# Two heads' results added into one 32-row slot of PSUM, in attentions with 16-wide heads

## The diff under test

The values get two forms in a slot of 32: an even head's channels lie in its columns 0 to 15 with zeros behind, an odd head's in columns 16 to 31 with zeros ahead. The products of two heads add into the same 32 rows of PSUM (start with the even head, stop with the odd one), so eight heads fill one tile of 128 rows. The transposes of the reciprocals, the copy to recT, the product into oT and the product with wo shrink from two tiles to one, and the loaded wo and the folded one are half as large. In the first attention the marks product, which took 3 rows, now takes all 128; the rows behind the third are zero.

```diff
@@ attention_phase; the same edits stand in routed_attention_phase
-        v = sb("v", [P, 2, NH, row])
+        v = sb("v", [P, 2, NH // 2, 4, HD])
-        recs = sb("recs", [P, 2, NH, row])
-        recT = sb("recT", [128, tiles * P])
-        oT = sb("oT", [128, tiles * P])
+        recs = sb("recs", [P, 2, NH, HD])
+        recT = sb("recT", [128, P])
+        oT = sb("oT", [128, P])
...
-        o_at = obank[:, 0:tiles * P]
-        z_at = obank[:, tiles * P:2 * tiles * P] if 2 * tiles * P <= 512 else m.quad_bank[:, 3, 0:tiles * P]
+        o_at, z_at = obank[:, 0:P], obank[:, P:2 * P]
...
-                    pe.matmul(qkbank[r][:, 0:4 * P], m.image_rows[0:TB, :], m.image_marks[0:TB, :], start=True, stop=False,
+                    pe.matmul(qkbank[r][:, 0:4 * P], m.image_rows, m.image_marks, start=True, stop=False,
...
-                    for tile in range(tiles):
-                        o = oT[:, tile * P:(tile + 1) * P]
-                        if ending == "channels":
-                            mm = pe.matmul(xbank[:, 0:P], wo[:, tile, :], o, start=(tile == 0), stop=(tile == tiles - 1))
-                        else:
-                            mm = pe.matmul(xbank[0:P, 0:D], o, wo[:, tile, :], start=(tile == 0), stop=(tile == tiles - 1))
-                    mm.then_inc(y_psum, 1)
+                    if ending == "channels":
+                        pe.matmul(xbank[:, 0:P], wo[:, :], oT[:, :], start=True, stop=True).then_inc(y_psum, 1)
+                    else:
+                        pe.matmul(xbank[0:P, 0:D], oT[:, :], wo[:, :], start=True, stop=True).then_inc(y_psum, 1)
...
-                    for tile in range(tiles):
-                        pe.transpose(z_at[:, tile * P:(tile + 1) * P],
-                                     recs[:, par, tile * heads_tile:(tile + 1) * heads_tile, :].rearrange("p n c -> p (n c)"),
-                                     m.ident[0:P, 0:P])
+                    pe.transpose(z_at, recs[:, par, :, :].rearrange("p n c -> p (n c)"), m.ident[0:P, 0:P])
                     pe.wait_ge(pt_ready, g * 2 + 2)
                     pe.wait_ge(v_ready, g + 1)
-                    for tile in range(tiles):
-                        for r in range(heads_tile):
-                            h = tile * heads_tile + r
-                            mm = pe.matmul(o_at[row * r:row * (r + 1), tile * P:(tile + 1) * P], v[:, par, h, :],
-                                           pT[:, par, head_at.index(h), :], start=True, stop=True)
+                    for s in range(2):
+                        for j in range(NH // 2):
+                            mm = pe.matmul(o_at[SLOT * j:SLOT * (j + 1), :], v[:, par, j, 2 * s:2 * s + 2, :].rearrange("p a c -> p (a c)"),
+                                           pT[:, par, head_at.index(2 * j + s), :], start=(s == 0), stop=(s == 1), skip_group_check=True)
...
-                    act.activation(v[:, q, :, 0:hd], xbank[0:P, 0:NH * hd].rearrange("p (n c) -> p n c", n=NH),
+                    act.activation(v[:, q, :, 0:4:3, :], xbank[0:P, 0:NH * hd].rearrange("p (j s c) -> p j s c", s=2, c=HD),
                                    ACT.Copy).then_inc(v_ready, 1)
...
-                                    .broadcast_to([P, tiles, heads_tile, row])).then_inc(recs_ready, 1)
+                                    .broadcast_to([P, tiles, heads_tile, HD])).then_inc(recs_ready, 1)
...
@@ Fold, tensor: wo of the second attention, one tile in place of two
-        for tile in range(2):
-            for c in range(4):
+        for c in range(4):
...
@@ routed_attention_phase, sync: the load of each group's wo
-                load(j - 3, wo, io[name + "_wo"], wo_loaded, y_psum, 256)
+                load(j - 3, wo, io[name + "_wo"], wo_loaded, y_psum, 128)
```

More of the change, by code:

```diff
@@ L233, in __init__ @@
         self.wqk = ctx.enter_context(nc.sbuf_tensor("a2_wqk", [128, 1, 512], F32))
-        self.wo = ctx.enter_context(nc.sbuf_tensor("a2_wo", [128, 2, D], F32))
-        self.f_in = m.YT[:, 0:128 + 256 + 256 + 4 * 256 + 4 * 128]
+        self.wo = ctx.enter_context(nc.sbuf_tensor("a2_wo", [128, D], F32))
+        self.f_in = m.YT[:, 0:128 + 256 + 256 + 4 * 128 + 4 * 128]
     def begin(self, sem):
@@ L246, in tensor @@
         pe.matmul(self.m.bank[0][:, 0:256], self.f_in[:, 0:128], self.f_in[:, 128:384], start=True, stop=True).then_inc(self.psum, 1)
-        for tile in range(2):
-            for c in range(4):
-                mm = pe.matmul(self.m.bank[1][:, tile * 128:(tile + 1) * 128],
-                               self.f_in[:, 640 + c * 256 + tile * 128:640 + c * 256 + (tile + 1) * 128],
-                               self.f_in[:, 1664 + c * 128:1664 + (c + 1) * 128], start=(c == 0), stop=(c == 3))
+        for c in range(4):
+            mm = pe.matmul(self.m.bank[1][:, 0:D], self.f_in[:, 640 + c * 128:640 + (c + 1) * 128],
+                           self.f_in[:, 1152 + c * 128:1152 + (c + 1) * 128], start=(c == 0), stop=(c == 3))
         mm.then_inc(self.psum, 1)
@@ L257, in scalar @@
         act.wait_ge(self.psum, 2)
-        act.activation(self.wo[:, :, :].rearrange("p t d -> p (t d)"), self.m.bank[1][:, 0:2 * D], ACT.Copy).then_inc(self.copied, 1)
+        act.activation(self.wo[:, :], self.m.bank[1][:, 0:D], ACT.Copy).then_inc(self.copied, 1)
     def piece(self, pool, k):
@@ L698, in attention_phase @@
         wv = sb("wv", [128, 1, NH * hd]) if w.wv is not None else None
-        wo = sb("wo", [128, tiles, D]) if not w.fold else w.fold.wo
+        wo = sb("wo", [128, D]) if not w.fold else w.fold.wo
         bn6 = sb("bn6", [P, 2, 6])
@@ L751, in _ @@
                 sp.dma_start(wqk[:, :, :], w.wqk).then_inc(w_loaded, 16)
-                sp.dma_start(wo[:, :, :], w.wo).then_inc(w_loaded, 16)
+                sp.dma_start(wo[:, :], w.wo).then_inc(w_loaded, 16)
             if w.wv is not None:
@@ L1015, in _ @@
         def _(dve):
-            if row > hd:
-                dve.memset(v[:, :, :, hd:row].rearrange("p a n c -> p (a n) c"), 0.0)
+            dve.memset(v[:, :, :, 1:3, :].rearrange("p u j a c -> p (u j) (a c)"), 0.0)
             dve.drain().then_inc(pads_set, 1)
@@ L2800, in routed_attention_phase @@
         wv = sb("wv", [128, 2, NH * HD])
-        wo = sb("wo", [128, 2, tiles * D])
+        wo = sb("wo", [128, 2, D])
         x = sb("x", [P, 2, 2, D])
@@ L2805, in routed_attention_phase @@
         qk = sb("qk", [128, 2, 2 * tiles, P])
-        v = sb("v", [P, 2, NH, SLOT])
+        v = sb("v", [P, 2, NH // 2, 4, HD])
         mx = sb("mx", [P, NH])
@@ L2812, in routed_attention_phase @@
         rec = sb("rec", [P, NH])
-        recs = sb("recs", [P, 2, NH, SLOT])
-        recT = sb("recT", [128, tiles * P])
-        oT = sb("oT", [128, tiles * P])
+        recs = sb("recs", [P, 2, NH, HD])
+        recT = sb("recT", [128, P])
+        oT = sb("oT", [128, P])
         marks = sb("marks", [128, 4 * P])
         xbank, qkbank, obank, ptbank, sbank = m.bank[0], m.bank[1], m.bank[2], m.bank[3], m.quad_bank
-        o_at, z_at = obank[:, 0:tiles * P], obank[:, tiles * P:2 * tiles * P]
+        o_at, z_at = obank[:, 0:P], obank[:, P:2 * P]
         scores = sbank[0:P, 0:heads_tile, 0:tiles * P].rearrange("p b (s j) -> p b s j", s=tiles)
@@ L2915, in step @@
                     pe.wait_ge(wo_loaded[q], landed(g, q))
[L2916 to L2919, removed]
+                    pe.matmul(xbank[0:P, 0:D], oT[:, :], wo[:, q, :], start=True, stop=True).then_inc(y_psum, 1)
                 if on(t, 2):
@@ L2991, in step @@
                     at_least(act, o_psum, g - 1)
-                    act.activation(v[:, q, :, 0:HD], xbank[0:P, 0:NH * HD].rearrange("p (n c) -> p n c", n=NH),
+                    act.activation(v[:, q, :, 0:4:3, :], xbank[0:P, 0:NH * HD].rearrange("p (j s c) -> p j s c", s=2, c=HD),
                                    ACT.Copy).then_inc(v_ready, 1)
@@ L2998, in _ @@
         def _(dve):
-            dve.memset(v[:, :, :, HD:SLOT].rearrange("p a n c -> p (a n) c"), 0.0)
+            dve.memset(v[:, :, :, 1:3, :].rearrange("p u j a c -> p (u j) (a c)"), 0.0)
             dve.drain().then_inc(pads_set, 1)
@@ L3034, in step @@
                                     rec[:, :].rearrange("p (r t) -> p t r", t=tiles).unsqueeze(3)
-                                    .broadcast_to([P, tiles, heads_tile, SLOT])).then_inc(recs_ready, 1)
+                                    .broadcast_to([P, tiles, heads_tile, HD])).then_inc(recs_ready, 1)
                 if on(t, 0):
@@ L3130, in qk_tiles @@
     return z.reshape(128, 512)
[L3133 to L3137, removed]
 def laid_out(a):
@@ L3189, in laid_out @@
     r["a0_wv"] = wqkv[:, 256:384].reshape(128, 1, 128)
-    r["a0_wo"] = head_rows(a["L0_attn_w_proj"].T)
+    r["a0_wo"] = a["L0_attn_w_proj"].T
     padded = lambda w, n: np.concatenate([w, np.zeros((w.shape[0], n - w.shape[1]), f)], 1)
@@ L3238, in laid_out @@
     same = np.kron(np.eye(NH, dtype=f), np.ones((HD, HD), f))
```

(8 more changed lines are left out.)

## The program it belongs to

```python
D_MODEL, N_HEADS, D_K = 128, 8, 16
def gqa(x, wq, wk, wv, wo, n_kv):
    q = (x @ wq).reshape(B, S, N_HEADS, D_K).transpose(0, 2, 1, 3)
    k, v = ...                      # n_kv heads each, repeated to 8
    scores = jnp.einsum('bhqd,bhkd->bhqk', q, k) / jnp.sqrt(jnp.float32(D_K))
    attn = jax.nn.softmax(scores, axis=-1)
    out = jnp.einsum('bhqk,bhkd->bhqd', attn, v)
    out = out.transpose(0, 2, 1, 3).reshape(B, S, D_MODEL)
    return out @ wo
# each image takes one of three weight sets with n_kv = 8, 4, 1
```

## Where the time went without the edit

| what | value |
|---|---|
| time, median of 3 runs | 1247.31 us (1246.75 to 1249.16) |
| span of the profiled execution | 1250.8 us, 29697 instructions |
| TensorE busy | 1122.6 us, 90% |
| weight loads busy | 929.6 us, 74% |
| VectorE busy | 918.1 us, 73% |
| ScalarE busy | 846.5 us, 68% |
| GpSimd busy | 531.3 us, 42% |
| first attention (a0): first to last output product | 62.9 to 177.4 us, 22 steps |
| second (a2) | 995.3 to 1088.8 us, 22 steps |
| third, routed (a3) | 1142.0 to 1240.6 us, 23 steps |

### One profiled run, no edit

The page is one execution under the profiler, slowest core; times in us unless marked ns, Lnnn a source line. Parts: engine busy times, 40 slices in busy tenths (PEclk is TensorE's granted clock), DMA queues, the critical chain, the costliest instruction groups (busy, mean ns, idle before and its releaser), DMA issues. The chain is left out here.

```text
span 1250.8 us, 29697 instructions
## 1 busy us (share of the span) xinstructions
PE 1122.6 (90%) x8717; PEld 929.6 (74%) x8717; DVE 918.1 (73%) x2770; ACT 846.5 (68%) x2821; POOL 531.3 (42%) x885
## 2 busy tenths in 40 slices
PE   8999989999998999887398689997899899869996
PEld 5678767888887888777287567785788788658884
DVE  0388856999977689966565487885899788655774
ACT  1388867787885555557253478887788499736895
POOL 0368874534403278866252643222441111033552
PEclk9899988999999999988599699999999999959998
DMA  7200002321110000001522200000543000034441
GB/s 289 96 2 3 2 1 53 94 83 66 64 52 23 1 2 2 1 1 34 196 65 47 73 9 6 6 2 1 137 121 101 13 2 2 3 100 117 137 138 48
DMA packets 50825, 68.54 MB, mean 55 GB/s; under 512 B 8100, under 2 KB 30904, under 8 KB 50424
## 3 DMA queue, kind: packets, MB, share of 16 engines
q1 hardware_dynamic: 44552, 55.23, 14.6%
q0 software_dynamic: 4432, 6.59, 2.0%
q10 hardware_dynamic: 1696, 4.98, 1.0%
HBM read 60.16 MB, written 6.71 MB: 53 GB/s over the span
## 5 line engine op out<-in xcount | busy, mean ns | idle before, releaser
L497 DVE TENSOR_TENSOR f_parts<-T,f_parts 128x512 fp32r<-128x512 f32 (+1 forms) x240 | 180.1, 789 | 21.7 <-ACT f_parts L481 19.9
L473 ACT ACTIVATE T<-quad_bank,f_b1s 128x512 f32<-128x512 f32 (+1 forms) x240 | 150.4, 648 | 43.0 <-PE quad_bank L444 33.7
L444 PE MATMUL quad_bank<-XP,f_wp 128*128 128x512 f32 (+1 forms) x720 | 167.0, 377 | 0.2 <-ACT T L473 0.2
L444 PEld LDWEIGHTS quad_bank<-XP,f_wp 128*128 128x128 f32 x720 | 127.4, 191 | 25.5 <-issue 0.8
L481 ACT ACTIVATE f_parts<-T 128x512 fp32r<-128x512 f32 (+1 forms) x240 | 132.5, 592 | 0.0
L964 ACT ACTIVATE a_late<-quad_bank,a_shift 108x108 f32<-108x108 f32 x352 | 119.0, 358 | 3.2 <-DVE a_shift L1033 2.2
L457 PE MATMUL bank<-f_parts,f_wp 128*128 128x512 f32 (+1 forms) x480 | 117.1, 380 | 4.5 <-DVE XT L506 2.0
L457 PEld LDWEIGHTS bank<-f_parts,f_wp 128*128 128x128 f32 x480 | 86.1, 193 | 23.2 <-DVE XT L506 2.7
L386 POOL TENSOR_TENSOR f_wp<-f_ws,const 128x512 fp32r<-128x512 f32 (+1 forms) x32 | 33.9, 1058 | 121.8 <-DMA f_ws<-in_f_w 59.4
L768 POOL TENSOR_TENSOR a_ve<-a_mv,const 108x1 f32<-108x1 f32 x44 | 8.4, 191 | 162.7 <-DVE a_mv L1090 161.9
L964 ACT ACTIVATION_READ_ACCUMULATOR a_late<-quad_bank,a_shift 108x1 f32 x352 | 75.4, 214 | 0.0
(11 more groups left out here) (470 smaller groups left out, 3164.4 us busy)
## 6 DMA issues: line engine op xcount, KB each, us to landing
a_late<-f_gates SPq DMA_DIRECT2D x64, 256.0 KB, 3.2
a_wqk<-in_a_wqk SPq DMA_DIRECT2D x24, 256.0 KB, 2.7
f_ws<-in_f_w SPq DMA_DIRECT2D x16, 256.0 KB, 3.8
pats<-in_patches SPq DMA_DIRECT2D x5, 648.0 KB, 9.8
pats<-in_patches ACTq DMA_DIRECT2D x5, 648.0 KB, 15.0
a_wo<-in_a_wo SPq DMA_DIRECT2D x24, 128.0 KB, 2.1
a_late<-f_gates SPq DMA_DIRECT2D x16, 128.0 KB, 3.5
f_w1a<-in_f_w SPq DMA_DIRECT2D x1, 2048.0 KB, 10.7
```

The lines of the kernel that those rows point to most:

```text
L444: mm = pe.matmul(self.m.quad_bank[:, q % 4, 0:w], self.wp[0][:, e % 2, a, c * 128:(c + 1) * 128], self.xp[:, b, t0:t0 + w], start=((a, b) ...
L473: act.activation(self.full[:, q % 4, 0:w], self.m.quad_bank[:, q % 4, 0:w], self.func, bias=self.b1s[:, e * self.chunks + c:e * self.chunk ...
L497: dve.tensor_tensor(self.lo[:, q % self.ring, 0:w], self.full[:, q % 4, 0:w], self.hi[:, q % self.ring, 0:w], ALU.subtract).then_inc(self. ...
```

## Timing with the edit

The kernel now needs 1.4% less time.

The changed kernel took 1235.01 us (1233.57 to 1237.28, 4 runs) against 1247.03 us for the kernel before. It is faster by between 1% and 2%: the ratio is 0.9863, with a 95% interval of 0.9828 to 0.9897. In a second set it took 1235.17 us, with a ratio of 0.988 (0.9837 to 0.9922). There the kernel before ran from 1243.58 to 1260.08 us, with a median of 1250.23, and the changed one from 1232.15 to 1238.79. So the gain is known only as some 12 us (the medians of the first set) to 17 us (its ratio, 0.0137 of 1247). Executions more than 1.5% above the fastest of the same kernel, all at a lower mean clock of TensorE, are left out of every ratio and median here.

The account below looks back on a forecast made before the run. The prediction took TensorE to bound all three attentions, with ScalarE next. Gains of 9.2, 5.9 and 6.9 us sum to 22, less 2 us at the stages' ends, 20: 1227 us, range 1219 to 1238.

Parts of the forecast that it names:

- the 22 us that the prediction added up: All three attentions: gains of 9.2 us in the first, 5.9 in the second and 6.9 in the third.
- The first attention has slack on the other engines: First attention: other engines leave room, so it should gain 0.42 us in each of 22 steps, 9.2 us.
- TensorE bounds the steps, and ScalarE is next: Steady attentions: TensorE busy 19.73 to 19.95 of 20 us; ScalarE, next limit, leaves gains of 0.27 and 0.30 us a step.
- The transposes and the output product: TensorE, each step: half the output product, about 0.28 us, and half of 0.19 us of transposes go, together 0.37 us.
- The eight products of probabilities and values: TensorE, each step: they stay eight, and their 16 records are left at 0.51 us.
- The marks product over 128 rows: First attention: the weight load, idle 0.19 us a step behind the three-row product, loads earlier, worth perhaps 0.1 us.
- VectorE's smaller tiles: VectorE: copy to recT and product into oT halve from 383 ns each, which only keeps VectorE out of the way.
- The loss at the stages' ends: Ends of the attention stages: 2 us of the 22 us gain is lost, leaving 20.
- The other side: Shared slots: second product not beside neighbours, 1.25 us more in each of 67 steps, 1311 us; chance of slower 0.04.

## Review

### Why the prediction was right in direction and range, and too large

The change makes the kernel faster because it takes instructions off TensorE, which set the steps of all three attentions. The gain is 12 to 17 us (ratio 0.9863, 0.9828 to 0.9897, and 0.988 in a second set), where 20 us had been forecast: 1235.0 us lies inside the range of 1219 to 1238, 8 us above the value named. The forecast's ratio, 0.984, lies inside both intervals, so the total alone does not show the shortfall; the stages of the profile do. They gave 15.2 to 17.6 us of the 22 us that the prediction added up, and about 3 us of what is missing belong to the first attention.

**"The first attention has slack on the other engines": this is the step that failed.** It was to gain 0.42 us in each of 22 steps, 9.2 us. Its steady steps went from 5.45 to 5.17 us and its stage from 114.3 to 108.6 or 107.9 us, about 6. GpSimd was busy 17.92 of 20 us in the same line of the profile before from which the other engines' shares were quoted, and it had been left out of the reckoning. It runs eleven instructions a step, one behind the other, in 5.21 us after the change, and TensorE waited for their result in nine of the steps between 75 and 155 us, 3.3 us in all. With two of them moved to VectorE the steps fell to 4.94 us; with one left out of the computation, to 4.93. In the first three steps, where GpSimd has fewer instructions, the change gained 0.52 us a step, more than was forecast. The 0.42 is also not the sum of the prediction's own terms, 0.37 and 0.1, and it gives no reason for that.

**TensorE bounds the steps, and ScalarE is next: the first half holds in the second and third attention and, before the change, in the first; the second half was not borne out.** With the output product issued twice in the changed kernel, 0.22 us more on TensorE, the second attention's steps grew by 0.16 us and the third's by 0.19. The prediction took 0.07 to 0.10 us a step off its own 0.37 in those two because ScalarE would fill up. But a copy moved away from ScalarE, busy 56.92 of 60 us, changed the third's steps by nothing.

**The transposes and the output product, 0.37 us of TensorE a step: the size was off a little.** The chain of waits in the third attention shows 0.32: the output product went from 0.62 to 0.40 us and not to half, and the transposes from 0.19 to 0.09. The eight products of probabilities and values took 0.51 us as forecast. The steps shortened by 0.26 us in the second attention, forecast 0.27, and by 0.24 in the third, forecast 0.30; their stages by 5.7 and 3.8 to 5.5 us, forecast 5.9 and 6.9. That these came near has luck in it: a reason that did not hold (ScalarE) and a term put at nothing (VectorE, below) partly cancel.

**The marks product over 128 rows, "perhaps 0.1 us": too small by three times, and the steady steps did not get both savings.** On TensorE it saved 0.30 us a step. Done alone in the kernel before, it brought the first attention to steps of 5.18 us; the slots alone, with the 3-row product back, ended at 5.21; both together at 5.17. Each alone reaches GpSimd's limit, so the two don't add there; in the first three steps they do (0.22 and 0.24 us alone, 0.52 together).

**VectorE's smaller tiles "only keep VectorE out of the way": wrong in the second attention.** With its reads 216 columns wide again, the steps of the changed kernel grew by 0.10 us in the second attention, 0.05 in the third and nothing in the first, 3.4 us in all; in the second attention that is 0.10 of the 0.26 us gained. Nor did the copy and the product halve: they went from 383 to 271 and 270 ns.

**The loss at the stages' ends, 2 us,** can't be read: the stretch between the first and the second attention took 813.8 to 824.6 us from one profile to the next, and the profiled execution before had 818.3, the one after 823.8.

**The other side did not come.** Two heads adding into one slot were to be slow if the second product could no longer run beside its neighbours. The 16 records took 0.51 us before and after.

### What to carry to other kernels

Before adding up what a busy engine saves, take each engine's round of one step, the short gaps between dependent instructions included, and cap the saving at the longest of the others; small instructions in a chain on GpSimd fill a step as surely as matmuls do. Take the shortest full round in the trace and not the average: GpSimd's steady rounds before the change averaged 5.45 us, which would have left no gain at all, while its first full round took 5.16, and the steps ended at 5.17. Two savings on one engine in one stage are then worth the distance to that cap, once, and either alone may bring it all. Move the chain first: here two instructions moved from GpSimd to VectorE were worth another 0.23 us a step.

### What the runs showed of the hardware

A product with few rows can cost more than one over all rows. The marks product over 3 rows took 0.30 us more of TensorE's time than over 128 rows, with the same 432 columns: 0.10 us before it, 0.09 behind it and 0.11 in the first products that follow. The Trainium skill, page TensorEngine Tiling (Array Packing), section Key Properties, says that a change of the tiling mode drains TensorE. The trace agrees in that the 3-row product has more time at both of its borders than the 128-row one; that it counts as another tiling mode is not shown by any run. The profile before showed only one piece of it as idle, 0.19 us.

TensorE's clock can stay at its lower level though the engine is never idle. In the kernel with the 3-row product put back the granted clock was 0.50 (1.2 GHz) for most of the first attention, in this stretch and those around it:

```profile
100.00:120.00 20.00, 20.00 (x131) 16.30 (x131) 10.34 (x42) 11.42 (x53) 9.42 (x22) 0.50 0.00 1
```

TensorE was busy 20.00 of 20 us, and a step took 8.84 us in place of 5.21. The kernel with only the second attention changed, which also has the 3-row product, showed the same for the whole stage, with steps of 9.45 us. In none of the ten profiles with the 128-row product was more than one step at a time of the first attention's steady part lengthened by the clock. Two of the four profiles with 3 rows show it and two do not. The clocks of the other executions point the same way: the mean granted clock was under 0.93 in 10 of the 91 executions with the 3-row product whose clock is on record, and in none of 64 with the 128-row one (lowest 0.932). Between two kernels that differ in nothing else and ran in one set, it was 3 of 7 against 0 of 6. That is too few to call the rows the cause, and how they would hold the clock down is open.
